# The first mixture of experts of a two-layer decoder, split four and twelve instead of eight and eight, with its constant terms gathered per token

## The chip, the cores and the metric

The kernel runs on one core of one Trainium2 chip. The metric is the device time of one execution in microseconds (us). The kernel before takes 634.27 us, the median of three runs (632.5 to 636.97). All times of stages below are microseconds from the start of the span of its profiled execution.

## The reference, cut to what matters

A decoder of two layers on 8 sequences of 256 tokens with 128 features (2048 tokens, 16 tiles of 128). Layer 0 is a gated scan, a cross attention of mLSTM kind and a mixture of 8 experts; layer 1 a causal scan, a cross attention and a second, different mixture. The change is in the first mixture:

```python
def _L0_ffn_ref(inputs, waff, W1, b1, W2, b2, affinity_threshold):
    num = jnp.einsum('bsd,ed->bse', inputs, waff)
    aff = num / (x_norm * w_norm[None, None, :] + 1e-09)
    cap = jnp.floor(S * jax.nn.sigmoid(aff.mean() - affinity_threshold)).astype(jnp.int32)
    tcr = jax.nn.one_hot(jnp.argmax(router_probs, axis=-1), E, dtype=inputs.dtype)
    ranks = jnp.argsort(jnp.argsort(-aff, axis=1), axis=1)
    dispatch = tcr * (ranks < cap)
    for each expert e:                       # a scan in the original
        xi = inputs * dispatch[..., e, None]
        out = out + gelu(xi @ W1[e] + b1[e]) @ W2[e] + b2[e]
```

A token is sent to one expert at most, and only if its rank among the 256 tokens of its sequence is below a cap that hangs on the mean over all affinities. The other seven experts (all eight for a dropped token) still add what they give for a zero input: gelu(b1[e]) @ W2[e] + b2[e]. G0 is the 8 x 128 table of gelu(b1[e]) @ W2[e].

## The kernel before

`build` writes five programs by hand, one for each engine's queue (SP, POOL, ACT, PE, DVE), joined by semaphores; an engine runs its instructions in the order of the code. An fp32 matrix product of the code stands in the trace as two matmul records (a slot's four hidden products as eight, the 32 products of G0 as 64).

Before the mixture. The front (0 to 57 us) loads, scans layer 0 and makes keys and values. Then TensorE makes G0 (L1199). The head loop (64.5 to 121.9) goes over 32 rows, 8 sequences by 4 heads; VectorE's `b_norm` of a sequence (L1770 the first of its instructions) stands in the second head of a later sequence, behind a power that POOL computes (L749).

Routing (121.9 to 161.6). The tokens' 16 tiles make 4 chunks of 4, and two parts of 8 tiles. TensorE turns the normalized tokens (`turn_xn`, L1091), multiplies them by the experts' rows (L1278); ScalarE copies the turns (L833) and squares the tokens (L923); POOL takes norms by a power (L754); VectorE makes affinities and the one-hot choice (L1850 on), TensorE prefix counts (`totals`, L1285), VectorE from them each token's row among the slots and each slot's expert (`places`, L1822 to L1843). POOL then sends tokens to their rows in DRAM by one indirect DMA a tile (L760). Affinities and one-hot are also turned (L1293) and copied for the ranks. VectorE makes `other_zeros`, for each expert the rows whose sum is what the other experts add, and `zero_out`, the sum for a dropped token, which SP stores at row C_ZERO. `keep_busy` (L1101) is ten matmuls on a scratch tile that feed nothing.

The slot loop (161.6 to 250.3). A part of 8 tiles needs 8 + 7 slots of 128 rows, in four groups of at most 4 slots; SP loads a group when all scatters of its part have landed (L620). TensorE's row of a slot is in the order: hidden product (L1345), turn of the next group, rank product of one tile (L1324, first 16 slots, one-hot rows by the turned affinities, 8 rows deep, fp32), down product of the slot ahead (L1357), and its bias product (L1358: ones by `other_zeros` of the slot's expert, 8 rows deep, fp32). ScalarE applies gelu (L968), VectorE copies the slot's first weights (`c_weights`), counts ranks (`count`) and copies a finished group's outputs (L1944), which SP stores (L630). VectorE's `rows_back` makes for each token the row to fetch: its own, or C_ZERO if dropped. POOL fetches token outputs by indirect DMA (L774): tiles 0 to 7 when the first part is stored, the others behind the last slot. SP also loads the rows `Va` of the next layer (L627) behind the last group's load.

Then comes layer 1: TensorE makes ten keys' worth of products for its cross attention (L1410), VectorE adds the fetched rows to the residual, POOL and VectorE normalize each chunk, TensorE turns it, ScalarE copies it (`d_copy`, L996).

## Time and profile before

| what | us |
|---|---|
| median of three runs | 634.27 (632.5 to 636.97) |
| profiled execution, its own time | 635.02 |
| its span | 633.1 |
| busy in the span: TensorE | 516.3 |
| VectorE | 352.9 |
| ScalarE | 250.9 |
| POOL | 228.5 |
| mean granted clock of TensorE | 0.90 |

The span is what the profiler sees from the first to the last instruction; 1.9 us of the execution's time lie around it. Busy time is summed over an engine's instructions. The granted clock is a share of full speed: 0.50 is 1.2 GHz and 1.00 is 2.4 GHz.

### The profile page before, as it was taken

How to read it: one execution, taken by the hardware profiler on the slowest of the kernel's cores; microseconds unless marked ns; L12 is line 12 of the kernel's file. 1: busy time of each engine (PE TensorE's matmuls, PEld its weight loads, DVE VectorE, ACT ScalarE, POOL GpSimd, SP SyncE). 2: the span in 40 equal slices, each digit the busy share in tenths (PEclk: the TensorE clock that was granted, in tenths of full speed). 3: DMA queues.
4: the chain of work that ended last, by engine and by line, in shares of the span. 5: the costliest groups of instructions: out<-in, count | busy, mean ns of one | idle time of the engine just before them, and what ended most of it. 6: DMA issues, size and time to landing. Idle time of an engine off the chain costs nothing.

```text
span 633.1 us, 13967 instructions
## 1 busy us (share of the span) xinstructions
PE 516.3 (82%) x5024; PEld 398.8 (63%) x5024; DVE 352.9 (56%) x1154; ACT 250.9 (40%) x548; POOL 228.5 (36%) x326
## 2 busy tenths in 40 slices
PE   3787998646999999878889999899868586899960
PEld 1456876534677898546656666666544476899950
DVE  3744478876434423566156666657553275656572
ACT  5745554422543454765414434334313123233310
POOL 5447087227400220711013333333227440517513
PEclk9998999955999999998999999999876597699985
DMA  9995000001683121101300111101102340145322
GB/s 297 267 329 172 0 2 1 2 0 38 161 50 54 33 57 31 36 2 57 147 1 1 19 20 18 10 10 19 18 8 48 116 76 18 51 114 146 90 71 79
DMA packets 120374, 42.21 MB, mean 67 GB/s; under 512 B 76946, under 2 KB 117780, under 8 KB 119572
## 3 DMA queue, kind: packets, MB, share of 16 engines
q1 hardware_dynamic: 117092, 34.83, 23.3%
q0 software_dynamic: 3072, 6.30, 3.5%
q8 instruction: 42, 0.69, 0.4%
q10 hardware_dynamic: 144, 0.20, 0.2%
q14 instruction: 24, 0.20, 0.1%
HBM read 24.14 MB, written 17.17 MB: 65 GB/s over the span
## 4 chain that ended last, share of the span: by engine, by line
PE 61%; DVE 18%; issue 6%; POOL 5%; ACT 5%; DMA 2%; DVEq 0%; POOLq 0%; ACTq 0%
PE bank L1592 8%; PE bank L1345 5%; PE bank L1410 5%; PE bank L1357 5%; PE bank L1453 4%; PE bank L1608 4%; PE bank L1515 3%; PE bank L1501 3%; DVE first_max_of L2074 3%; PE bank L1436 2%; POOL hv L749 2%; PE bank L1395 2%; PE bank L1358 2%; PE bank L1324 2%; PE bank L1456 1%
## 5 line engine op out<-in xcount | busy, mean ns | idle before, releaser
L797 POOL TENSOR_SCALAR_AFFINE_SELECT score_room<-score_room 128x256 f32<-128x256 f32 x128 | 48.2, 409 | 125.3 <-ACT score_room L1032 125.3
L1032 ACT ACTIVATE score_room<-bank 128x1152 f32<-128x1152 f32 (+1 forms) x43 | 48.3, 1123 | 104.8 <-PE bank L1504 104.8
L1592 PE MATMUL bank<-sel_room 128*128 128x128 f32 x424 | 62.3, 294 | 1.1 <-issue 1.0
L1592 PEld LDWEIGHTS bank<-sel_room 128*128 128x128 f32 x424 | 56.3, 207 | 3.4 <-issue 1.5
L968 ACT ACTIVATE h_room<-bank,scan_room 128x128 f32<-128x128 f32 x120 | 34.4, 370 | 46.4 <-PE bank L1345 46.4
L2061 DVE TENSOR_REDUCE first_max_of<-bank 128x3 f32<-128x384 f32 (+1 forms) x43 | 23.9, 556 | 51.6 <-PE bank L1456 51.6
L819 POOL DMA_INDIRECT w_room<-part_outputs,f_rows x32 | 31.2, 975 | 41.9 <-DMA part_outputs<-sel_room 33.0
L811 POOL DMA_INDIRECT part_rows<-XN,f_rows x32 | 31.5, 983 | 39.4 <-DVE f_rows L2024 31.2
L774 POOL DMA_INDIRECT XN<-slot_outputs,from_row x16 | 16.0, 1000 | 80.1 <-DVE from_row L1915 50.4
L1076 ACT ACTIVATE h_room<-bank 128x256 f32<-128x256 f32 x53 | 20.4, 384 | 56.5 <-PE bank L1592 56.5
L1608 PE MATMUL bank<-ctxT,h_room 128*128 x212 | 35.4, 292 | 6.6 <-DVE h_room L2128 6.3
L2074 DVE TENSOR_REDUCE first_max_of<-bank 128x3 f32<-128x768 f32 (+1 forms) x43 | 40.6, 943 | 0.0
L1345 PE MATMUL bank<-XNT,scan_room 128*128 128x128 f32 x240 | 34.7, 288 | 0.7 <-ACT XNT L956 0.7
L1608 PEld LDWEIGHTS bank<-ctxT,h_room 128*128 128x128 f32 x212 | 29.5, 202 | 8.6 <-issue 8.3
L1515 PE MATMUL bank<-score_room,v_room 128*32 128x128 f32 (+1 forms) x512 | 32.0, 375 | 3.5 <-POOL score_room L797 3.5
L2046 DVE COPY sel_room<-scan_room 128x512 f32 x53 | 23.1, 437 | 19.9 <-issue 18.0
L1357 PE MATMUL bank<-w_room,h_room 128*128 x240 | 33.3, 282 | 0.1
L1436 PE MATMUL bank<-neg_ij_b,ident_b 128*128 128x256 bf16 x128 | 21.4, 276 | 14.0 <-DVE first_max_of L2074 13.1
L2128 DVE TENSOR_TENSOR h_room<-bank,h_room 128x256 f32<-128x256 f32 x53 | 22.4, 423 | 18.3 <-ACT h_room L1076 10.3
L1357 PEld LDWEIGHTS bank<-w_room,h_room 128*128 128x128 f32 x240 | 29.1, 191 | 5.3 <-issue 5.3
L1501 PE MATMUL bank<-QM,w_room 32*128 32x256 f32 x256 | 31.6, 442 | 0.9 <-ACT score_room L1032 0.9
L1345 PEld LDWEIGHTS bank<-XNT,scan_room 128*128 128x128 f32 x240 | 29.0, 191 | 4.7 <-ACT XNT L956 0.9
(306 smaller groups left out, 1176.1 us busy)
## 6 DMA issues: line engine op xcount, KB each, us to landing
w_room<-in_w SPq DMA_DIRECT2D x2, 2048.0 KB, 11.4
part_outputs<-sel_room SPq DMA_DIRECT2D x11, 256.0 KB, 2.7
scan_room<-in_w SPq DMA_DIRECT2D x1, 2048.0 KB, 8.4
...
```

The source lines that it names most:

```text
L797: last = pool.affine_select(cells, cells, [[0, 2], [1, P]], ALU.is_ge, 0.0, base=0, channel_multiplier=-1)
L968: last = act.activation(hS[:, n % 2, k, :], ps[2 + n % 2][:, k * P:(k + 1) * P], ACT.Gelu, bias=b1_now[:, n % 2, k:k + 1])
L1032: act.activation(pT[:, v % RING, 0:n, :], banks(3, n)[:, :, 0:CUT], ACT.Exp, scale=-float(AD) ** -0.5).then_inc(e_p, 1)
L1345: last = pe.matmul(ps[2 + n % 2][:, k * P:(k + 1) * P], w1_now[:, n % 2, k * P:(k + 1) * P], xgT[:, g % C, i * P:(i + 1) * P], start=True, ...
L1357: pe.matmul(o, hS[:, n % 2, k, :], w2[:, bass.ds(e, 1), k, :], start=(k == 0), stop=False)
L1410: last = pe.matmul(bank[OW * j:OW * (j + 1), (g - 4 * q) * P:(g - 4 * q + 1) * P], w[:, g, :], tokens[:, j], start=True, stop=True)
L1436: pe.matmul(cells, ident_b[:], neg_ij_b[:].unsqueeze(1).to_broadcast([P, 2, P]), start=True, stop=False, skip_group_check=True)
L1501: pe.matmul(ps[3 + n % 3][:, 0:S], KT[rows, m, 0:P], QM[rows, m % AHEAD, :], start=True, stop=True)
L1515: last = pe.matmul(o, w, pT[:, n // 3 % RING, n % 3, i * S:CUT if i else S], start=(i == 0), stop=(i == 1))
L1592: last = pe.matmul(ps[n % 2][:, k * P:(k + 1) * P], w12_now[:, n % 2, k * P:(k + 1) * P], turned, start=True, stop=True)
L1608: last = pe.matmul(ps[3 + group % 2][:, (m % CT) * P:(m % CT + 1) * P], f_hS[:, n % 2, GH + k, :], w3[:, bass.ds(e, 1), k, :], start=(k == ...
L2074: dve.tensor_reduce(best[:, :, AD + 1], banks(0, n)[:, :, P:CUT], AX.X, ALU.max).then_inc(e_max, 1)
```

## The change

Names first. `C_PARTS` becomes 4 and 12 tiles (11 and 19 slots, 3 and 5 groups; 30 slots and 8 groups as before). `RANK_DELAY` moves the rank product of tile t into slot t + 3. For the ranks, `split` on VectorE cuts each affinity into three bf16 numbers that add up to it (`aff3`) and writes the one-hot three times (`oh3`), so that one bf16 product, 24 rows deep, takes the place of the fp32 one. The bias product goes out of the slots. In its place TensorE makes `others` in routing, for each expert the sum of the other experts' G0 rows and of all rows of b2, 8 x 128; SP stores it as a table in DRAM, POOL gathers a row of it for each token by the token's expert (`e_row`, 16 indirect DMAs), and VectorE adds it to the residual (`base_residual`) in slots 20 to 23. A dropped token fetches the G0 row of its expert, which SP stores behind each part's outputs.

Moved: the products of G0 from ahead of the head loop into routing, behind the first part's totals; `b_norm` from the second head to the third; POOL's power for `b_norm` ahead of its power for a chunk's normalization; VectorE's second affinities behind the first part's places; two of the four route turns into slots 1 and 2; the fetch, the sum and the normalization of chunk 0 into slots 25 and 28. `d_copy` of layer 1 waits for a store of slot outputs. Behind the last slot, POOL fetches twelve tiles, before eight.

```diff
-C_PARTS = (range(0, T // 2), range(T // 2, T))
-C_TILES = T // 2
-C_PART_SLOTS = C_TILES + E - 1
-C_PART_GROUPS = -(-C_PART_SLOTS // CT)
-C_SLOTS = len(C_PARTS) * C_PART_SLOTS
-C_GROUPS = len(C_PARTS) * C_PART_GROUPS
-C_ZERO = C_PART_SLOTS * P
+C_CUT = T // 4
+C_PARTS = (range(0, C_CUT), range(C_CUT, T))
+C_TILES = [len(part) for part in C_PARTS]
+C_PART_SLOTS = [n + E - 1 for n in C_TILES]
+C_PART_GROUPS = [-(-n // CT) for n in C_PART_SLOTS]
+C_SLOTS = sum(C_PART_SLOTS)
+C_GROUPS = sum(C_PART_GROUPS)
+C_ZERO = [n * P for n in C_PART_SLOTS]
...
-                if g == C_PART_GROUPS - 1:
-                    sp.wait_ge(c_zout, 1)
+                if g == C_PART_GROUPS[0] - 1:
+                    sp.wait_ge(c_z, 1)
+                    sp.dma_start(others_d, others[:]).then_inc(c_zrow, 16)
                     for h in range(len(C_PARTS)):
-                        sp.dma_start(y_d[h][C_ZERO:C_ZERO + 1], zero_out[0:1, :]).then_inc(c_zrow, 16)
+                        sp.dma_start(y_d[h][C_ZERO[h]:C_ZERO[h] + E], G0[:]).then_inc(c_zrow, 16)
...
+            def norm_of_part(h):
+
+                at = slice(C_PARTS[h].start, C_PARTS[h].stop)
+                pool.wait_ge(c_sq, C_PARTS[h].stop)
+                pool.tensor_tensor(xnm[:, at], xsq[:, at], power[:, 1:2].to_broadcast([P, C_TILES[h]]), ALU.pow).then_inc(pow_done, 1)
...
+                if b == B - 1:
+                    rstd_of(EARLY)
+                    norm_of_part(0)
+                pool.wait_ge(pow_asked, b + 1)
+                pool.tensor_tensor(hv[:], hv2[:], power[:, 0:1].to_broadcast([P, 2 * NH]), ALU.pow).then_inc(pow_done, 1)
                 if chunk_behind(b + 1) is not None:
                     rstd_of(chunk_behind(b + 1))
-                if b == B - 1:
-                    rstd_of(EARLY)
-                pool.wait_ge(pow_asked, b + 1)
...
-                pool.tensor_tensor(xnm[:, at], xsq[:, at], power[:, 1:2].to_broadcast([P, C_TILES]), ALU.pow).then_inc(pow_done, 1)
-
             pool.wait_ge(c_zero, 16 * len(C_PARTS))
             for h, part in enumerate(C_PARTS):
                 pool.wait_ge(c_rows, h + 1)
                 for t in part:
                     pool.indirect_dma_start(out=xg_d[h], out_offset=bass.IndirectOffsetOnAxis(ap=to_row[:, t:t + 1], axis=0),
                                             in_=XN[:, t, :], in_offset=None).then_inc(c_sent[h], 16)
...
-            pool.wait_ge(c_zrow, 16 * len(C_PARTS))
+            pool.wait_ge(c_zrow, 16 * (1 + len(C_PARTS)))
+            pool.wait_ge(c_split, len(C_PARTS))
+            for h, part in enumerate(C_PARTS):
+                pool.wait_ge(c_sent[h], 16 * C_TILES[h])
+                for t in part:
+                    pool.indirect_dma_start(out=XN[:, t, :], out_offset=None, in_=others_d,
+                                            in_offset=bass.IndirectOffsetOnAxis(ap=e_row[:, t:t + 1], axis=0)).then_inc(token_back[t // CT], 16)
+            early = C_CUT // CT
             slots_are_stored(0)
-            for c in range(2):
+            for c in range(early):
+                pool.wait_ge(c_badd, c + 1)
                 fetch_tokens(c, range(CT))
...
             slots_are_stored(1)
-            for c in range(2):
-                fetch_tokens(c + 2, range(CT - 1))
-                rstd_of(c)
-                fetch_tokens(c + 2, range(CT - 1, CT))
-            for c in range(2, C):
-                scale_and_offset(c)
+            pool.wait_ge(c_badd, C)
+            fetch_tokens(early, range(CT))
+            for c in range(early, C):
+                if c + 1 < C:
+                    fetch_tokens(c + 1, range(CT - 1))
+                if c < 2:
+                    rstd_of(c)
+                else:
+                    scale_and_offset(c)
+                if c + 1 < C:
+                    fetch_tokens(c + 1, range(CT - 1, CT))
...
+                if layer == 3:
+                    act.wait_ge(slot_stored[C_GROUPS - C + c], 16)
...
-                for src, bank in ((aff, 6), (oh, 7)):
+                for src, bank in zip((aff3, oh3), ROUTE_BANK[c]):
                     for i in range(CT):
-                        last = pe.transpose(ps[bank][0:E, i * P:(i + 1) * P], src[:, c * CT + i, :], ident)
+                        last = pe.matmul(ps[bank][0:3 * E, i * P:(i + 1) * P], src[:, c * CT + i].rearrange("p a e -> p (a e)"), ident_b[:],
+                                         start=True, stop=True)
                 last.then_inc(c_turn, 1)
 
             pe.wait_ge(b_dec, R)
             pe.wait_ge(b_ct, R)
-            turn_xn(0)
-            turn_xn(1)
+            for c in range(C_CUT // CT):
+                turn_xn(c)
             affinities(0)
-            turn_xn(2)
             totals(0)
-            pe.wait_ge(b_num, 2 * B - 1)
+            pe.wait_ge(c_gb, 1)
+            pe.wait_ge(s_w2, 16)
+            for e in range(E):
+                for k in range(FK):
+                    last = pe.matmul(ps[5][0:E, 0:D], gz[:, e, k, :], w2[:, e, k, :], start=(e == 0 and k == 0),
+                                     stop=(e == E - 1 and k == FK - 1))
+            last.then_inc(c_g0, 1)
+            for c in range(C_CUT // CT, C):
+                turn_xn(c)
+            affinities(1)
+            pe.wait_ge(c_g0c, 1)
+            pe.matmul(ps[2][0:E, 0:D], not_own[:], G0[:], start=True, stop=False)
+            pe.matmul(ps[2][0:E, 0:D], ones[0:E, 0:E], col("b2")[0:E, :], start=False, stop=True).then_inc(c_mean, 1)
             turn_routes(0)
-            turn_xn(3)
-            affinities(1)
-            turn_routes(1)
             totals(1)
             pe.wait_ge(c_sum, 1)
-            pe.matmul(ps[2][:, 0:1], ones[:], asum[:], start=True, stop=True).then_inc(c_mean, 1)
-            pe.wait_ge(c_others, 1)
-            pe.matmul(ps[3][0:1, 0:D], ones[0:E, 0:1], every_zero[:], start=True, stop=True).then_inc(c_zsum, 1)
-            turn_routes(2)
-            turn_routes(3)
+            pe.matmul(ps[3][:, 0:1], ones[:], asum[:], start=True, stop=True).then_inc(c_mean, 1)
...
                 for k in range(FK):
-                    pe.matmul(o, hS[:, n % 2, k, :], w2[:, bass.ds(e, 1), k, :], start=(k == 0), stop=False)
-                pe.matmul(o, ones[0:E, :], other_zeros[:, bass.ds(e, 1), :], start=False, stop=True).then_inc(c_y, 1)
+                    last = pe.matmul(o, hS[:, n % 2, k, :], w2[:, bass.ds(e, 1), k, :], start=(k == 0), stop=(k == FK - 1))
+                last.then_inc(c_y, 1)
 
...
                     if i == 0 and g + 1 < C_GROUPS:
                         c_turn_group(g + 1)
-                if n < T:
-                    ranks(n)
-                if n == 1:
-                    pe.wait_ge(c_turned, C)
+                if n in (1, 2):
+                    if n == 1:
+                        pe.wait_ge(c_expert, 2)
+                    turn_routes(n + 1)
+                if 0 <= n - RANK_DELAY < T:
+                    ranks(n - RANK_DELAY)
                 if n >= 1:
                     c_down(n - 1)
...
-                if h == 1 and b >= 2:
+                if h == 2 and b >= 2:
                     b_norm(b - 2)
...
+            def split(h):
+
+                n = C_TILES[h]
+                part = slice(C_PARTS[h].start, C_PARTS[h].stop)
+                high, mid, low = (aff3[:, part, i, :] for i in range(3))
+                dve.tensor_copy(oh3[:, part], oh[:, part].unsqueeze(2).to_broadcast([P, n, 3, E]))
+                link(dve.tensor_copy(high, aff[:, part]))
+                link(dve.tensor_tensor(den[:, part], aff[:, part], high, ALU.subtract))
+                link(dve.tensor_copy(mid, den[:, part]))
+                dve.tensor_tensor(low, den[:, part], mid, ALU.subtract)
+                link(dve.tensor_scalar(e_row_f[:, part], pm[:, part], -1.0, float(E), ALU.mult, ALU.add))
+                dve.tensor_copy(e_row[:, part], e_row_f[:, part]).then_inc(c_split, 1)
+
             affinities(0)
+            b_norm(B - 1)
+            dve.wait_ge(b_num, 2 * B)
+            norm_stats(EARLY + 1)
+            places(0)
+            norm_apply(EARLY)
             norm_apply(EARLY + 1)
-            places(0)
-            affinities(1)
-            dve.tensor_reduce(asum[:], aff[:], AX.XY, ALU.add).then_inc(c_sum, 1)
-            link(dve.tensor_scalar(not_own[:], ident[0:E, 0:E], -1.0, 1.0, ALU.mult, ALU.add))
-            dve.tensor_tensor(every_zero[:], G0[:], col("b2")[0:E, :], ALU.add)
-            link(dve.tensor_tensor(other_zeros, G0[:].unsqueeze(1).to_broadcast([E, E, D]),
-                                   not_own[:].unsqueeze(2).to_broadcast([E, E, D]), ALU.mult))
-            dve.tensor_tensor(other_zeros, other_zeros, col("b2")[0:E, :].unsqueeze(1).to_broadcast([E, E, D]), ALU.add).then_inc(c_others, 1)
-            places(1)
-            dve.wait_ge(c_mean, 1)
-            dve.scalar_tensor_tensor(out=zc[:], in0=ps[2][:, 0:1], scalar=1.0 / (T * P * E), in1=col("thr"),
-                                     op0=ALU.mult, op1=ALU.subtract).then_inc(c_z, 1)
-            dve.wait_ge(c_zsum, 1)
-            dve.tensor_copy(zero_out[0:1, :], ps[3][0:1, 0:D]).then_inc(c_zout, 1)
-            dve.wait_ge(c_sig, 1)
-            link(dve.tensor_scalar(cap[:], sg[:], float(S), 4.0, ALU.mult, ALU.max))
-            link(dve.tensor_scalar(cap[:], cap[:], float(S), None, ALU.min))
-
+            split(0)
+            dve.wait_ge(c_g0, 1)
+            dve.tensor_copy(G0[:], ps[5][0:E, 0:D]).then_inc(c_g0c, 1)
...
+            affinities(1)
+            dve.tensor_reduce(asum[:], aff[:], AX.XY, ALU.add).then_inc(c_sum, 1)
+            dve.wait_ge(c_mean, 1)
+            dve.tensor_copy(others[:], ps[2][0:E, 0:D]).then_inc(c_z, 1)
+            dve.wait_ge(c_mean, 2)
+            dve.scalar_tensor_tensor(out=zc[:], in0=ps[3][:, 0:1], scalar=1.0 / (T * P * E), in1=col("thr"),
+                                     op0=ALU.mult, op1=ALU.subtract).then_inc(c_z, 1)
+            split(1)
+            places(1)
+            dve.wait_ge(c_sig, 1)
+            link(dve.tensor_scalar(cap[:], sg[:], float(S), 4.0, ALU.mult, ALU.max))
+            link(dve.tensor_scalar(cap[:], cap[:], float(S), None, ALU.min))
...
+            def base_residual(c):
+                dve.wait_ge(token_back[c], 16 * CT)
+                ch = X[:, c * CT:(c + 1) * CT, :]
+                dve.tensor_tensor(ch, XN[:, c * CT:(c + 1) * CT, :], ch, ALU.add).then_inc(c_badd, 1)
...
+                if 0 <= c < C:
+                    base_residual(c)
+                for c in range(early):
+                    if n == C_SLOTS - 5 + c:
+                        d_stats(3, c)
+                    if n == C_SLOTS - 2 + c:
+                        d_norm(3, c)
```

TensorE's row from the last values of the head loop on, through routing; names are tile and operands, x is a count of instructions. Before:

```order
L1258 MATMUL bank<-const,h_room 128x128 x4
L1091 MATMUL bank<-const,XN 128x128 x8
L1278 MATMUL bank<-small,XNT 128x8 x8
L1091 MATMUL bank<-const,XN 128x128 x4
L1285 MATMUL bank<-oh,const 128x64
L1286 MATMUL bank<-oh,ones 128x64
L1293 MATMUL bank<-const,aff 8x128 x4
L1293 MATMUL bank<-const,oh 8x128 x4
L1091 MATMUL bank<-const,XN 128x128 x4
L1278 MATMUL bank<-small,XNT 128x8 x8
```

And after the change:

```order
L1284 MATMUL bank<-const,h_room 128x128 x4
L1128 MATMUL bank<-const,XN 128x128 x4
L1304 MATMUL bank<-small,XNT 128x8 x4
L1311 MATMUL bank<-oh,const 128x32
L1312 MATMUL bank<-oh,ones 128x32
L1334 MATMUL bank<-w_room,gz 8x128 x32
L1128 MATMUL bank<-const,XN 128x128 x12
L1304 MATMUL bank<-small,XNT 128x8 x12
L1341 MATMUL bank<-G,not_own 8x128
L1342 MATMUL bank<-small,ones 8x128
L1320 MATMUL bank<-ident_b,aff 24x128 x4
L1320 MATMUL bank<-ident_b,oh 24x128 x4
```

One chunk, not two, stands ahead of the first part's totals; G0 (L1334) stands behind them and ahead of the turns of the other twelve tiles, and the route turns are 24 rows high.

TensorE's row in the slot loop, from a down product to the next. Before:

```order
L1357 MATMUL bank<-w_room,h_room 128x128
L1358 ISA
L1358 MATMUL bank<-sel_room,ones 128x128
L1345 MATMUL bank<-XNT,scan_room 128x128 x4
L1324 MATMUL bank<-sel_room,h_room 128x256
L1351 TENSOR_LOAD expert_of
L1351 ISA x2
L1357 ISA
```

And after the change:

```order
L1387 MATMUL bank<-w_room,h_room 128x128
L1375 MATMUL bank<-XNT,scan_room 128x128 x4
L1363 MATMUL bank<-const,score_room 128x128 x4
L1355 MATMUL bank<-sel_room,h_room 128x256
L1381 TENSOR_LOAD expert_of
L1381 ISA x2
L1387 ISA
```

The bias product is gone; the rank product (L1355) stands where it stood, and the slot shown also has the next group's turn (L1363).

POOL's row from the last power of the head loop on. Before:

```order
L749 TENSOR_TENSOR hv<-hv,power 128x8
L689 TENSOR_TENSOR rstd<-vareps,power 128x4
L754 TENSOR_TENSOR xnm<-xsq,power 128x8 x2
L760 DMA slot_rows<-XN,to_row 1920x128 x16
L763 MEMSET v_room 128x32
L764 MEMSET v_room 128x256
L774 DMA XN<-slot_outputs,from_row 128x128 x11
L689 TENSOR_TENSOR rstd<-vareps,power 128x4
L774 DMA XN<-slot_outputs,from_row 128x128 x4
```

And after the change:

```order
L760 TENSOR_TENSOR xnm<-xsq,power 128x4
L769 TENSOR_TENSOR hv<-hv,power 128x8
L704 TENSOR_TENSOR rstd<-vareps,power 128x4
L777 DMA slot_rows<-XN,to_row 1408x128 x4
L760 TENSOR_TENSOR xnm<-xsq,power 128x12
L777 DMA slot_rows<-XN,to_row 2432x128 x12
L782 MEMSET v_room 128x32
L783 MEMSET v_room 128x256
L802 DMA XN<-other_outputs,e_row 128x128 x16
L794 DMA XN<-slot_outputs,from_row 128x128 x4
L704 TENSOR_TENSOR rstd<-vareps,power 128x4
L794 DMA XN<-slot_outputs,from_row 128x128 x7
```

The first norms are taken ahead of the last power of the head loop, the sixteen gathers (L802) stand between the scatters and the first fetch, and four fetches, not eight, stand ahead of the last slot's.

## Rows read from the trace of the kernel before

**Rows 1.** Windows by stage: us, busy PE, PEld, DVE, ACT, POOL; clock, DMA, GB/s

```profile
54.00:58.00 4.00, 4.00 (x22) 3.78 (x23) 3.75 (x10) 3.09 (x8) 0.99 (x2) 0.60 0.48 131
64.50:121.90 57.40, 49.62 (x422) 41.18 (x422) 42.85 (x126) 27.31 (x73) 28.84 (x25) 1.00 0.00 1
121.90:161.60 39.70, 23.28 (x109) 16.22 (x106) 25.85 (x104) 14.60 (x47) 20.11 (x19) 0.57 0.12 37
161.60:212.20 50.60, 50.60 (x320) 39.72 (x320) 21.38 (x100) 21.17 (x69) 4.36 (x6) 1.00 0.54 68
```

**Rows 2.** Chain that ended last, in order of time: start, us, what

```profile
57.44 7.08 PE bank L1199 x64
...
65.30 0.27 PE bank L1229
...
66.45 0.11 PE bank L1229
...
170.26 1.09 PE bank L1345 x8
171.35 0.62 PE bank L1324 x2
171.97 1.09 PE bank L1357 x8
173.06 0.41 PE bank L1358 x2
...
217.17 0.89 PE bank L1357 x8
```

**Rows 3.** Timeline of VectorE: start, us, line, operation; in brackets idle before

```profile
58.68 0.17 DVE L1747 COPY wsum<-bank 128x8 f32<-128x8 f32 x1
...
135.15 0.23 DVE L1850 TENSOR_TENSOR den<-xnm,wn 128x64 f32<-128x64 f32 x1 [2.72 <-POOL xnm L754]
...
137.52 0.23 DVE L1814 TENSOR_TENSOR oh<-pri,pm 128x64 f32<-128x64 f32 x1
...
151.40 0.21 DVE L1822 COPY scan_room<-bank 128x64 f32<-128x64 f32 x1
...
155.62 0.17 DVE L1843 CAST expert_of<-expert_f 128x15 int32<-128x15 f32 x1
```

**Rows 4.** Waits of VectorE, 64 to 132 us: sum, pieces, longest

```profile
DVE hq L1770 <- POOL hv L749: 7.0, 8, 1.7
```

**Rows 5.** Timeline of POOL

```profile
125.75 1.01 POOL L689 TENSOR_TENSOR rstd<-vareps,power 128x4 f32<-128x4 f32 x1 [2.85 <-DVE vareps L1634]
...
143.93 1.64 POOL L754 TENSOR_TENSOR xnm<-xsq,power 128x8 f32<-128x8 f32 x1 [8.81 <-ACT sqj L923]
...
253.16 0.95 POOL L774 DMA_INDIRECT XN<-slot_outputs,from_row  x1 [25.73 <-DMA slot_outputs<-XNT]
```

**Rows 6.** Timeline of ScalarE

```profile
122.49 0.60 ACT L833 ACTIVATE XNT<-bank 128x512 f32<-128x512 f32 x1 [1.18 <-PE bank L1091]
...
124.71 0.60 ACT L833 ACTIVATE XNT<-bank 128x512 f32<-128x512 f32 x1
...
268.08 0.59 ACT L996 ACTIVATE XNT<-bank 128x512 f32<-128x512 f32 x1
```

**Rows 7.** Timeline of TensorE

```profile
156.72 3.74 PE L1101 MATMUL bank<-warm,ident_b 128*128 128x512 bf16 x10
161.59 1.16 PE L1345 MATMUL bank<-XNT,scan_room 128*128 128x128 f32 x8 [0.69 <-ACT XNT L956]
...
250.31 9.59 PE L1410 MATMUL bank<-ctxT,aw 128*32 128x128 f32 x320 [0.65 <-DVE XNT L1944]
```

**Rows 8.** POOL's groups of instructions, 120 to 290 us: busy, mean ns, idle before

```profile
L774 POOL DMA_INDIRECT XN<-slot_outputs,from_row x16 | 16.0, 1000 | 80.1 <-DVE from_row L1915 50.4 <-DMA slot_outputs<-XNT 25.7 <-issue 4.0
L760 POOL DMA_INDIRECT slot_rows<-XN,to_row x16 | 15.9, 995 | 4.8 <-issue 4.8
```

**Rows 9.** SP's queue: start, us until done, transfers

```profile
169.64 21.71 SPq L627 DMA_DIRECT2D v_room<-v_rows  x8
```

178 lines of the change are left out of this document (91 added, 87 removed).

## The prediction, made before the changed kernel ran

> **What bounds the kernel now.** I read the table by stage first. In the first mixture's slot loop TensorE is busy without a gap (50.60 of 50.60 us), and in the head loop ahead of it for 49.62 of 57.40 us; the stage between them, routing, is the opposite: TensorE works 23.28 of 39.70 us and its mean granted clock is 0.57 [rows 1]. So the slot loop is priced by TensorE's instructions, and routing by its chain of waits. The chain of work that ended last then tells what one slot costs. With a rank product in it: hidden product 1.09, rank 0.62, down product 1.09, bias product 0.41, together 3.21; without a rank the down product takes 0.89 [rows 2], together 2.39. The 0.20 that the down product gains without a rank in front of it, and that the hidden product (same count and shape) pays behind a bias product, I read as the price of going from an 8-row product to a 128-row one. The change takes both 8-row fp32 products out of the slot, so both go with it.
>
> **G0 leaves the front.** The 64 matmuls that make G0 take 7.08 us on the chain, and the heads' first matmul stands at 65.30 [rows 2]. Without them it waits for VectorE's copy of wsum, which ends at 58.85 [rows 3]: start at 58.95, a gain of 6.35.
>
> **b_norm one head later.** VectorE waits 7.0 us in eight pieces for POOL's power [rows 4]; six of them stand inside the head loop, an even share of which is 5.2. The change puts a third multiply of the same kind in front of each, where two stand now. Gain between nothing (TensorE, busy 49.62 of 57.40, becomes the limit) and 5.2; I take 2.5.
>
> **Routing, on the old time axis.** A part of four tiles needs only one power of four columns, which POOL can do right after rstd at 125.75; the four-column one takes 1.01, the eight-column one 1.64 [rows 5]. VectorE's affinities of the first part thus start near 127.9 instead of 135.15; the nine steps took 2.6 for 64 columns [rows 3], for 32 I take 2.2, so 130.1, and TensorE's totals end at 131.1. Then G0 stands in TensorE's queue, in front of the turns of chunks 1 to 3, where VectorE still has other work: it is hidden from VectorE, but not from ScalarE. At the full clock G0 takes 7.1, at half 14.2. For most of routing the engine stood at 1.2 GHz, after waiting more than working [rows 1]. In the stretch before G0 (keys and values) it fell to that level too and came back to 2.4 GHz within one run of matmuls: from 54 to 58 TensorE is busy all the time at a mean of 0.60 [rows 1], so 3.2 of these 4 us ran at half the clock. I take the same for G0, in which half of 3.2 is lost: 8.7, so G0 ends at 139.8. What is late next: the three chunks' copies and squares on ScalarE, 2.22 each (122.49 to 124.71) [rows 6], so 147.1 with the first turn; POOL's power of twelve columns, 2.3 by the two rows above, 149.4; affinities of 96 columns, 3.1, 152.5; totals and the sum, 2.1, 154.6. In TensorE's queue stand the route turn (0.8), ten warming matmuls (3.7) [rows 7], the group's turn and its copy (1.0): first hidden product at 160.2, against 161.59 before [rows 7]. VectorE splits the second part meanwhile (seven steps of some 0.25) and finds places: 4.4 for 64 columns [rows 3], 5.0 for 96, done at 161.6.
>
> **The slot loop.** Before, the first four slots take 161.59 to 173.47, that is 11.9: three times 3.21 and a start-up of 2.2 [rows 2, 7]. After, no rank stands in them (RANK_DELAY is 3; the first comes in slot 3), but the wait for the places and two route turns: four times 1.78 and 2.2, so 9.3, and slot 4 begins at 169.5 instead of 173.47: gain 4.0, routing's 1.4 in it. From there to the last copy the kernel before needs 76.8 (to 250.27) [rows 7]. After: hidden and down product 0.89 each, 1.78 a slot; a bf16 product of 256 columns takes 0.11 [rows 2] where the fp32 one took 0.62. Whether 24 rows pay the two changes of row count as 8 do is shown nowhere: 0.11 or 0.51, and I take 0.42, nearer to the 8-row case. 15 slots with a rank at 2.20, 11 without at 1.78, six group turns of four matmuls at 0.11, the last down product and copy 1.55: 56.8, a gain of 20.0.
>
> **What the loop now waits for.** POOL needs 1.29 for one indirect DMA (15.9 busy and 4.8 of issue for 16) [rows 8]. The second part's places come at 160.5, its twelve scatters last to 176, and its first group, landed and loaded near 180.3, is wanted at slot 8 near 179.5: 1 us. SP issues the eight loads of Va only behind that; they kept it for 21.71 [rows 9], and the stores of slot outputs queue behind them, so near 203. VectorE's copy of group 4 needs the first store, in slot 20 near 206: nothing to 3, I take 1. POOL's sixteen gathers from the table of zero outputs run from 177 to 198, before slot 20 adds them. The fetch of chunk 0 waits for the first part's stores and for that add, and is wanted in slot 25: about 9.3 us later for four issues and a landing near 8; with the stats of chunk 0 in VectorE's row, another 1. Sum 3, bounds 0 and 8.
>
> **Costed at nothing.** The first part's split and G0's copy on VectorE lie in its wait for the second power (to 149.4), not_own in the front's wait for the gates, TensorE's two products for the other experts' bias ahead of the second totals, SP's three small stores ahead of the second part's loads. ScalarE's new wait for the store of the last four groups, ahead of its copies in the next layer, is over 2.9 behind the loop, when it still copies keys. Without their cover the first two cost some 3, the others under 1 each.
>
> **The tail.** The last twelve rather than eight tiles are fetched after the loop, four more issues, 5.1. They have cover. After the loop TensorE makes ten keys for 9.59, and the first fetch starts 2.9 behind the loop's end [rows 5, 7]. Chunk 0 is normalized inside the loop now. Chunk 1 (four issues, landing, stats, power, apply) is ready 14.0 behind the end; its copy came at 268.08, which is 17.8 [rows 6]. Cover gone, the excess would be paid whole; I cost it at nothing, bound 4.
>
> **Sum.** 6.35 + 2.5 + 4.0 + 20.0 - 3.0 = 29.9. The profiled execution took 635.02 (span 633.1 and 1.9 around it), so 605.1 for the same execution. It stood 0.75 above the median of 634.27; forecast 604.5.
>
> **A rule that speaks against it.** The grouped rows of POOL show indirect DMAs of a mean 1000 ns and of 995 ns [rows 8]: eight of the former run in the slot loop, where VectorE copies weights in each slot, the latter mostly ahead of it. The Trainium skill, SBUF — State Buffer, sections "SBUF: two separate sides" and "A bandwidth-pool intuition that's wrong", says that an fp32 copy of VectorE from SBUF to SBUF locks GpSimd out of a port it needs for writing descriptors, and gives 620 ns alone against 3100 ns beside such a copy. By that figure sixteen gathers would take 40 us more (an estimate from that page), by the rows about nothing; the trace does not agree with the price here.
>
> **Rivals.**
> *G0 stays at half speed.* For: from 121.9 to 161.6 the clock is 0.57 on the whole, with 23.28 us of TensorE's work in it [rows 1]. Against: the rise between 54 and 58, within one run of matmuls without a gap, as G0 is. It ends 5.5 later, everything behind it too: 610.
> *The loop is held by the second part's transfers.* For: SP's order puts Va and then all stores behind twelve scatters; sixteen gathers share the DMA queues with Va. Against: four output buffers. At the bound of 8 for the stalls and with the tail's 4 it is 613.5. That 24-row products cost more than I take adds 1.4.
> *POOL is the bound (slower than before).* Sixteen gathers stand ahead of every fetch in POOL's queue. The room for them is from 177 to slot 23 near 212, 35 us, 2.2 each. Every 0.1 us above that costs the loop 1.6; to use up the 30 and come out 1% slower each would have to take 4.5. Then 641 or more. Rows show 1.29. The rule of the Trainium skill above (SBUF — State Buffer) names such a mechanism.
> *The fetch behind the loop sets the end.* For: twelve tiles instead of eight, and the next layer needs all. Against: 3.8 of slack on the first chunk that waits. With the whole 17.8 of cover gone it is 622.
> On the good side: 0.11 per rank (5 less), no stalls (3), the whole of b_norm (2.7): 594.
>
> **How the numbers follow.** Forecast 0.50; G0 at half speed 0.22; transfers 0.18; good side, below 598, 0.05; fetch behind the loop 0.03; POOL the bound 0.02. For 8 in 10 the range takes in the forecast's own, both large rivals and most of the good side: 594 to 615. Measured runs tell about 1% from no change, 6.3 us; only POOL as the bound is slower, and a small part of the fetch and the transfers ends within it: faster 0.95, same 0.03, slower 0.02.
>
> **What would show it.** In the profile of the change: the heads' first matmul at about 59; G0 on TensorE behind the totals, 8 to 9 us long, with the clock rising in it; the first hidden product near 151 (160.2 less 8.85); slots of 2.2 with a rank and 1.8 without, TensorE without a gap; the last output copy near 220.5; the twelve fetches behind it without a wait by TensorE longer than before. Wrong it would be if slots stay above 2.5, if TensorE waits for a DMA in slots 8 or 20 to 25 for more than 3 us together, or if ScalarE waits for token rows in the next layer.

## The result, and the profile after

The changed kernel takes 610.82 us, the median of four runs (609.6 to 616.88); the kernel before, on the same chip, 635.62 (632.5 to 638.16). The ratio is 0.9636, 95% interval 0.9568 to 0.9704: faster by 24.8. The forecast was 604.5 in a range of 594 to 615, so a gain of 29.9. The sign and the slot loop came as forecast; some 5 to 6 us of the gain did not come. Runs over 1.5% above the fastest of the same comparison are left out of a ratio, which concerns two runs of one kernel below.

The profiled execution is the slowest of the four, 616.88 with a span of 615.1. The changed kernel was run twice more among the experiments below, so there are three profiles of it. Marks of the timelines, each stage from the mark ahead of it:

| stage | before | forecast | first profile | second | third |
|---|---|---|---|---|---|
| start to the heads' first matmul | 65.30 | 58.95 | 58.88 | 58.72 | 58.62 |
| to the last turn of head values | 56.06 | 53.56 | 55.95 | 56.02 | 56.01 |
| to the first hidden product | 40.23 | 38.84 | 39.86 | 39.66 | 39.63 |
| slot loop, to the first key product | 88.72 | 69.1 | 69.59 | 68.81 | 69.63 |
| from there to the end of the span | 382.79 | 382.79 | 390.82 | 381.49 | 384.61 |
| span | 633.1 | 603.2 | 615.1 | 604.7 | 608.5 |

The forecast column is the prediction's own sum, set against the profile of before: the head loop less 2.5, routing less 1.4, 4.0 less 1.4 of slots 0 to 3 and 20.0 less 3.0 in the slot loop. Up to the loop's end the three profiles lie 2.8 to 3.8 behind the forecast (223.2 to 224.3 against 220.45), nearly all of it in the head loop and in routing. Behind the loop's end the same kernel differs by 9.3 from one execution to the next.

The windows by stage of the changed kernel, in the columns of [rows 1]: head loop, routing, G0 within routing, slot loop.

```profile
58.80:115.40 56.60, 50.23 (x417) 41.53 (x418) 42.96 (x126) 27.26 (x72) 34.43 (x30) 0.97 0.03 8
115.40:154.70 39.30, 25.57 (x158) 18.88 (x156) 25.91 (x117) 12.58 (x43) 12.59 (x11) 0.70 0.09 27
123.50:133.00 9.50, 9.50 (x65) 6.76 (x64) 8.28 (x43) 0.00 (x0) 4.16 (x4) 0.73 0.04 14
154.70:224.30 69.60, 65.91 (x542) 60.38 (x542) 38.35 (x156) 40.52 (x132) 31.66 (x34) 1.00 0.60 90
```

Routing's mean clock is 0.70 where it was 0.57, and the mean over G0 is 0.73, neither at the full clock nor at half. The slot loop is 19 us shorter, and TensorE has small gaps in it now.

Its timeline of TensorE, the lines that the forecast spoke of (start, length, what; in brackets the idle time before it):

```profile
58.88 0.27 PE L1255 MATMUL bank<-gp,sel_room 96*128 96x256 bf16 x1 [1.29 <-DVE wsum L1780]
...
123.47 9.64 PE L1334 MATMUL bank<-w_room,gz 128*8 128x128 f32 x64
133.04 1.09 PE L1128 MATMUL bank<-const,XN 128*128 128x128 f32 x8
...
149.08 0.60 PE L1320 MATMUL bank<-ident_b,aff 128*24 128x128 bf16 x4 [1.71 <-DVE e_row L1912]
...
150.44 3.12 PE L1138 MATMUL bank<-warm,ident_b 128*128 128x512 bf16 x9 [0.33 <-issue]
...
154.69 1.16 PE L1375 MATMUL bank<-XNT,scan_room 128*128 128x128 f32 x8 [0.69 <-ACT XNT L989]
...
203.70 1.13 PE L1375 MATMUL bank<-XNT,scan_room 128*128 128x128 f32 x8 [0.34 <-issue]
...
214.57 1.13 PE L1375 MATMUL bank<-XNT,scan_room 128*128 128x128 f32 x8 [1.17 <-issue]
```

The heads start where they should, G0 takes 9.6 and not 8.7, the second route turn waits 1.71 for VectorE, the first hidden product comes at 154.69 where about 151 was forecast, and the loop's later part has two small waits ahead of hidden products. (A third one, 0.52 for the last gelu, stands ahead of its last down product.)

The chain of work in the slot loop, one slot with a rank product and one without:

```profile
175.25 0.21 PE bank L1355
175.46 1.09 PE bank L1387 x8
176.55 0.89 PE bank L1375 x8
...
205.92 0.89 PE bank L1375 x8
206.81 0.89 PE bank L1387 x8
```

With a rank 0.21, 1.09 and 0.89, together 2.19 (forecast 2.20); without 0.89 and 0.89, 1.78 (forecast 1.78).

### The profile page after: what moved, and what is told of

Same layout as the page of the kernel before. It is cut to its first block, busy times and chain, and to the rows that moved or that the text cites. A ratio compares the mean times of both kernels' runs of the same rounds, so it can differ in the third digit from the quotient of the medians.

```text
span 615.1 us, 13829 instructions
## 1 busy us (share of the span) xinstructions
PE 495.1 (80%) x4946; PEld 383.8 (62%) x4950; DVE 355.5 (58%) x1169; ACT 251.1 (41%) x548; POOL 243.6 (40%) x342
## 4 chain that ended last, share of the span: by engine, by line
PE 62%; DVE 17%; ACT 6%; issue 6%; POOL 4%; DMA 3%; DVEq 0%; SPq 0%; POOLq 0%; ACTq 0%
PE bank L1624 7%; PE bank L1442 5%; PE bank L1387 5%; PE bank L1375 4%; PE bank L1485 4%; PE bank L1640 4%; PE bank L1547 4%; PE bank L1533 3%; PE bank L1468 3%; DVE first_max_of L2136 3%; PE bank L1427 3%; PE bank L1334 2%; PE bank L1259 2%; PE bank L1488 1%; PE bank L1556 1%
## 5 line engine op out<-in xcount | busy, mean ns | idle before, releaser
L1624 PE MATMUL bank<-sel_room 128*128 128x128 f32 x424 | 60.5, 288 | 0.9 <-issue 0.7
L1624 PEld LDWEIGHTS bank<-sel_room 128*128 128x128 f32 x424 | 54.2, 200 | 3.4 <-issue 1.3
L1003 ACT ACTIVATE h_room<-bank,scan_room 128x128 f32<-128x128 f32 x120 | 34.3, 366 | 25.5 <-PE bank L1375 24.8
L1547 PE MATMUL bank<-score_room,v_room 128*32 128x128 f32 (+1 forms) x512 | 33.3, 387 | 3.5 <-POOL score_room L832 3.5
L1375 PE MATMUL bank<-XNT,scan_room 128*128 128x128 f32 x240 | 32.0, 276 | 2.2 <-issue 1.5
L794 POOL DMA_INDIRECT XN<-slot_outputs,from_row x16 | 16.2, 1016 | 32.3 <-DVE X L1979 15.6
```

What stands on the lines that cost most here:

```text
L1003: last = act.activation(hS[:, n % 2, k, :], ps[2 + n % 2][:, k * P:(k + 1) * P], ACT.Gelu, bias=b1_now[:, n % 2, k:k + 1])
L1375: last = pe.matmul(ps[2 + n % 2][:, k * P:(k + 1) * P], w1_now[:, n % 2, k * P:(k + 1) * P], xgT[:, g % C, i * P:(i + 1) * P], start=True, ...
L1547: last = pe.matmul(o, w, pT[:, n // 3 % RING, n % 3, i * S:CUT if i else S], start=(i == 0), stop=(i == 1))
L1624: last = pe.matmul(ps[n % 2][:, k * P:(k + 1) * P], w12_now[:, n % 2, k * P:(k + 1) * P], turned, start=True, stop=True)
```

## The experiments

All are made from the changed kernel by one edit and timed beside the kernel before. Over all its 16 runs the changed kernel's median is 610.4 (606.55 to 616.88), so a difference of about 1 us between two kernels is not to be told here; the stages of a profile are sharper.

### The changed kernel again

No edit.

> The changed kernel once more, for a second profile and more times. In its first profile the stretch from the first key product behind the slot loop to the 306.85 mark (a wide reduce of the cross attention) took 82.6 us against 78.4 before, and the next but one stretch 63.9 against 59.2, both at a lower mean granted clock. Theory A (chance of one execution): in this profile the two stretches come back to 78 to 80 and 59 to 60 us, and the time is 609 to 611. Theory B (a cost of the change): both come again within 1 us, and the time stays at 611 or more.

Measured: 609.0 (606.55 to 615.63), ratio 0.9614 (0.9574 to 0.9654). Theory A: from the first key product to the same wide reduce it is 78.1 now, 78.4 before, 82.6 in the first profile; the other stretch that the expectation speaks of is 58.1, 59.2 and 63.8. (A third profile, below, has 80.0 and 61.2.) What differs is the clock: the four gate products of the next layer (six matmuls of 128 x 512 each) take 2.84 at the full clock, and 4.3 to 5.4 where it fell. The windows behind the slot loop, first of the first profile, then of this one:

```profile
224.30:615.00 390.70, 315.83 (x3679) 239.96 (x3682) 216.07 (x649) 134.88 (x223) 134.81 (x217) 0.88 0.20 49
```

```profile
223.20:604.60 381.40, 307.13 (x3682) 235.97 (x3682) 216.24 (x649) 134.26 (x223) 135.01 (x217) 0.91 0.20 50
```

The work is the same; TensorE's busy time differs by 8.7 and the mean clock is 0.88 against 0.91.

### b_norm back in the second head

```diff
-                if h == 2 and b >= 2:
+                if h == 1 and b >= 2:
                     b_norm(b - 2)
...
-                    k = r - (NH * (BC * c + 3) + 2)
+                    k = r - (NH * (BC * c + 3) + 1)
```

> The changed kernel with b_norm back in the second head. Theory A (TensorE and ScalarE set the pace of the head loop, the move only takes away a wait that was hidden): the time stays within 1 us of the changed kernel, VectorE's wait for POOL's power in the head loop is back to about 6 us, and the head loop is still 56 to 57 us long. Theory B (the term of 2.5 of the prediction is right, and something else ate it): 2 to 3 us slower than the changed kernel, the head loop 59 us.

Measured: 610.31 (609.15 to 614.23). As to the time and the head loop's length, 55.99 against 55.95 to 56.02 with the move, that is theory A. The wait itself does what it should. VectorE's row for it, up to 116 us, changed kernel, then this one (sum, pieces, longest; the one piece left in the changed kernel stands behind the last head):

```profile
DVE hq L1801 <- POOL hv L769: 1.7, 1, 1.7
```

```profile
DVE hq L1801 <- POOL hv L769: 4.6, 6, 0.9
```

And the chain's shares by line in the head loop, again changed kernel, then this one:

```profile
by line: PE bank L1259 16.5%; PE bank L1275 13.2%; DVE score_room L1811 9.8%; issue 7.8%; PE bank L1260 7.6%; PE bank L1255 5.3%; DVE hh L1802 3.7%; POOL hv L769 2.9%; DVE XN L1674 2.6%; DVE hq L1801 2.6%; ACT h_room L968 2.5%; PE bank L128
```

```profile
by line: POOL hv L769 20.8%; DVE score_room L1811 10.2%; issue 9.0%; PE bank L1259 6.1%; DVE hq L1794 5.4%; DVE hh L1792 5.4%; DVE hv L1795 5.4%; DVE hh L1802 5.1%; DVE hq L1801 4.7%; DVE XN L1674 3.8%; DVE stats L1658 3.0%; PE bank L1260 2
```

With the move POOL's power falls from a fifth of the chain to 3%, and TensorE's score and value products (L1259, L1275) take its place. TensorE's chain is shorter than POOL's, though, as TensorE's last value products show, first of the kernel before, then of the changed kernel, of this one, and of the next one (the move, with G0 in front):

```profile
119.14 1.52 PE L1249 MATMUL bank<-score_room,v_room 128*64 128x256 f32 x16 [1.87 <-DVE score_room L1780]
```

```profile
111.39 2.74 PE L1275 MATMUL bank<-score_room,v_room 128*64 128x256 f32 x16 [1.95 <-DVE score_room L1811]
```

```profile
113.10 1.52 PE L1275 MATMUL bank<-score_room,v_room 128*64 128x256 f32 x16 [1.87 <-DVE score_room L1811]
```

```profile
118.72 1.64 PE L1286 MATMUL bank<-score_room,v_room 128*64 128x256 f32 x16 [1.94 <-DVE score_room L1817]
```

Counted from the heads' first matmul they start at 53.8 before and 53.8 here, but at 52.5 with the move: it gained 1.3. Then they take 2.74 to 2.83 in the changed kernel's three profiles, where the clock has fallen (0.63 to 0.69 from 112 to 116; 1.00 here), and that takes the 1.3 back. VectorE and POOL keep a part of it: the power of twelve columns starts 82.4 behind the heads here, 81.5 to 81.6 with the move, the first hidden product 96.3 and 95.6 to 95.8. The medians cannot tell so little.

### G0 back ahead of the heads

```diff
+            pe.wait_ge(a_add, C)
...
+                    last = pe.matmul(A_OUT[0:E, 0:D], gz[:, e, k, :], w2[:, e, k, :], start=(e == 0 and k == 0),
+                                     stop=(e == E - 1 and k == FK - 1))
...
-                    last = pe.matmul(ps[5][0:E, 0:D], gz[:, e, k, :], w2[:, e, k, :], start=(e == 0 and k == 0),
-                                     stop=(e == E - 1 and k == FK - 1))
...
-            dve.tensor_copy(G0[:], ps[5][0:E, 0:D]).then_inc(c_g0c, 1)
```

The new products stand ahead of the head loop, the old ones stood behind `totals(0)`; VectorE's copy of G0 moves to the front with them.

> The changed kernel with G0's products back ahead of the head loop. Theory A (in routing G0 stands in the chain, because the turns of twelve tiles queue behind it on TensorE): heads start 6.4 later, the power of twelve columns starts 4.5 earlier after the heads than in the changed kernel (bounded by VectorE's normalized tokens at 131.3 there), so the time is 1 to 3 us longer than the changed kernel's. Theory B (G0 in routing is hidden behind other work, as the prediction's 6.35 takes it): 5.5 to 6.5 us longer.

Measured: 613.68 (609.63 to 617.79), so 3 to 5 slower than the changed kernel. Heads start at 66.22, 7.3 to 7.6 later. The twelve-column power comes 77.3 behind the heads' first matmul instead of 81.5 to 81.6, so 4.3 nearer, by its number the 4.5 of theory A. But only 3.0 to 3.2 of that lie in routing, behind the last turn of head values; 1.1 to 1.2 lie in the head loop, which is 54.83 long here, since its last value products take 1.64 (above). And from the power to the first hidden product it takes 15.2 instead of 14.2, so that product is 4.0 to 4.4 later. Neither theory's number: the move is worth some 4, a third less than the 6.35 of theory B. Its window of routing and two lines of TensorE's timeline:

```profile
121.70:158.70 37.00, 21.37 (x96) 16.20 (x94) 26.03 (x116) 12.58 (x43) 14.06 (x13) 0.52 0.10 29
```

```profile
137.80 2.01 PE L1128 MATMUL bank<-const,XN 128*128 128x128 f32 x8 [6.03 <-DVE XN L1678]
...
153.04 4.45 PE L1138 MATMUL bank<-warm,ident_b 128*128 128x512 bf16 x10
```

Without G0 in it TensorE waits 6 us in routing at one place, has a mean clock of 0.52 there, and turns eight tiles in 2.01; right behind G0 the same turns take 1.09 (133.04 above), and ten warming matmuls 3.1 to 3.5 instead of 4.45.

### The second route turn in slot 0

```diff
             pe.matmul(ps[3][:, 0:1], ones[:], asum[:], start=True, stop=True).then_inc(c_mean, 1)
-            turn_routes(1)
             keep_busy(ps[0], 10)
...
-                if n in (1, 2):
+                if n in (0, 1, 2):
```

The second part of the edit stands on TensorE and, for the copies, on ScalarE, which copies only the first chunk's turns ahead of the loop.

> The changed kernel with the second route turn (chunk 1) and its copies moved from ahead of the warming matmuls into slot 0. Theory A (that turn waits for VectorE's split of the second part and holds TensorE's queue, which the prediction left out): the first hidden product comes 2 to 3 us earlier against the power of twelve columns, and the time falls by 1 to 2.5, since two copies of 0.6 stand ahead of the first gelu. Theory B (the start is set by VectorE's places or ScalarE): no change within 1 us.

Measured: 609.34 (607.6 to 615.98): no difference, which by the time is theory B. The first hidden product does come 1.5 earlier against the power of twelve columns (12.7 instead of 14.2), less than theory A had, and the loop is 72.26 long, 2.6 to 3.5 more. Where it goes, in TensorE's timeline:

```profile
158.96 1.81 PE L1385 MATMUL bank<-w_room,h_room 128*128 x8 [2.07 <-ACT h_room L1002]
160.56 1.91 PE L1373 MATMUL bank<-XNT,scan_room 128*128 128x128 f32 x8
```

ScalarE's two copies stand ahead of the first gelu, TensorE waits 2.07 for it where it waited 0.80, and the next products run at half the clock (1.81 and 1.91; 1.15 and 1.06 in the changed kernel).

### Warming matmuls on both sides of that turn

```diff
+            keep_busy(ps[0], 5)
             turn_routes(1)
-            keep_busy(ps[0], 10)
+            keep_busy(ps[0], 5)
```

> The changed kernel with five of the ten warming matmuls moved ahead of the second route turn, so that they fill TensorE's wait for VectorE's split. Theory A (that wait of 1.7 us is on the path to the first slot): first hidden product 1.3 to 1.7 earlier against the power of twelve columns, and, other than with the turn in slot 0, nothing given back, since the clock is kept up and ScalarE's copies stay ahead of the loop: 1 to 1.5 us faster. Theory B (ScalarE's copies of that turn become the last thing the first slot waits for): under 0.5.

Measured: 611.24 (609.67 to 614.63): not faster. The first hidden product is 0.8 nearer to the power (13.3) and not 1.3 to 1.7, since the first five warming matmuls ran at half the clock and took 2.29. The loop is 70.34 long, with a wait of 1.36 where the changed kernel's profiles have 0.19 to 0.61. Its cause is in VectorE's timeline, in its copy of the fifth group's outputs, which the weights of the next slot stand behind:

```profile
202.83 0.69 DVE L2027 COPY XNT<-bank 128x512 f32<-128x512 f32 x1 [0.62 <-DMA slot_outputs<-XNT]
```

The copy reuses the first group's buffer and waits for its store, which SP issued at 198.16, behind the eight loads of Va. In the changed kernel SP issued it at 197.50, and the copy ran at 202.23 without a wait. So the wait for the split was on the path, but taking it away is worth less than 1 us, and here a store took that back.

### A product of 8 rows, and of 128 rows, behind each down product

```diff
-                    last = pe.matmul(o, hS[:, n % 2, k, :], w2[:, bass.ds(e, 1), k, :], start=(k == 0), stop=(k == FK - 1))
-                last.then_inc(c_y, 1)
+                    pe.matmul(o, hS[:, n % 2, k, :], w2[:, bass.ds(e, 1), k, :], start=(k == 0), stop=False)
+                pe.matmul(o, ones[0:E, :], zero_row[0:E, :], start=False, stop=True).then_inc(c_y, 1)
```

In the second kernel the last line is `pe.matmul(o, ones[:, :], zero_row[:, :], ...)`.

> The changed kernel with an fp32 product of 8 rows put back behind each down product; its right side is a tile of zeros, so the outputs stay the same. Theory A (the prediction: the product costs 0.41 by itself and 0.20 more on the hidden product behind it, 0.61 in each of 30 slots): 18 us slower than the changed kernel, slots with a rank 2.8 long. Theory B (only its columns cost, as for a 128-row product of the same shape, 0.22): 6 to 7 us slower, slots with a rank 2.4.

> As the run with the 8-row product of zeros, but with all 128 rows (128 rows of ones by 128 rows of zeros; the outputs stay the same): the same count of products and columns, no change of the row count between neighbours. Theory A (the price lies in going from 128 rows to 8 and back): 6 to 8 us slower than the changed kernel, 0.22 to 0.26 a slot. Theory B (any extra product of its own costs 0.61): 18 us slower, as with 8 rows.

Measured: 623.53 (621.45 to 625.73) with 8 rows, 613.22 (612.72 to 621.09) with 128. The chain in the slot loop, with 8 rows:

```profile
183.61 0.21 PE bank L1355
183.82 1.09 PE bank L1387 x8
184.91 0.41 PE bank L1388 x2
185.32 1.09 PE bank L1375 x8
```

and with 128 rows:

```profile
182.92 0.21 PE bank L1355
183.13 1.09 PE bank L1387 x8
184.22 0.22 PE bank L1388 x2
184.44 0.89 PE bank L1375 x8
```

A slot with a rank is 2.80 and 2.41 long, against 2.19 without either: 0.61 for the 8-row product and 0.22 for the 128-row one. Theory A for both, in the slot. The whole is smaller than 30 times that for 8 rows, or 18: the loop is 84.4 long, 15 more than the changed kernel's. TensorE's waits of 0.34, 1.17 and 0.52 are gone in it, as the longer slots cover them, and the first four slots, which wait for ScalarE, pay 1.5 together instead of 2.4. The median is 13 to 14.5 up. The loop with 128 rows is 74.3, 5 more, and the median some 3 up, where theory A had 6 to 8.

### Parts of eight and eight

```diff
-C_CUT = T // 4
+C_CUT = T // 2
```

> The changed kernel with parts of eight and eight tiles, all else as it is. Theory A (the cut at four brings the first part's totals, and with them G0, 3 us earlier on TensorE, and that is what the first slot waits for; the shorter second power and affinities give 1 back): first hidden product about 2 later, the time 1 to 4 us longer than the changed kernel's. Theory B (the start waits for the affinities of all 16 tiles anyway, and the even cut makes the second part's steps shorter): no slower, first hidden product up to 1 earlier.

Measured: 608.51 (606.27 to 611.28), ratio 0.9586 (0.9549 to 0.9623): theory B, not slower, and with more at the first slot than the 1 us it had. From the heads' first matmul to the first hidden product it takes 92.2, where the changed kernel takes 95.6 to 95.8: chunk 1 belongs to the first part now, so the second route turn waits for nothing. The loop then gives it back, 72.0. TensorE's longest wait in it (another, of 0.64, stands at 212.63), and VectorE's row ahead of it:

```profile
217.04 1.13 PE L1375 MATMUL bank<-XNT,scan_room 128*128 128x128 f32 x8 [2.39 <-issue]
```

```profile
213.62 0.69 DVE L1985 TENSOR_TENSOR X<-XN,X 128x512 f32<-128x512 f32 x1 [1.09 <-DMA XN<-slot_outputs,from_row]
...
216.42 0.43 DVE L1957 COPY scan_room<-w_room 128x512 f32 x1 [0.58 <-issue]
```

With the even cut two chunks are fetched and summed inside the loop. VectorE waits 1.09 for the second chunk's rows, then makes its sum and statistics, and the weights of the next slot (L1957), which TensorE's hidden product needs, stand behind all of it.

### Chunk 0's work in pieces

```diff
-                    if n == C_SLOTS - 5 + c:
-                        d_stats(3, c)
-                    if n == C_SLOTS - 2 + c:
-                        d_norm(3, c)
+                    if n == C_SLOTS - 5:
+                        c_residual(c)
+                    if n == C_SLOTS - 4:
+                        dve.wait_ge(c_acc, c + 1)
+                        tile_stats(c * CT, (c + 1) * CT)
+                    if n == C_SLOTS - 3:
+                        chunk_variance(c)
+                    if n == C_SLOTS:
+                        d_norm(3, c)
```

> The changed kernel, cut at four, with chunk 0's sum, statistics, variance and normalization in pieces over slots 25, 26, 27 and behind the last weights. Theory A (TensorE's idle piece of 1.0 to 1.2 us ahead of the hidden product near the 214 mark is the wait for weights that VectorE copies behind those statistics): that piece is gone or under 0.3, the loop 68 to 68.5 us long, the time 1 us shorter than the changed kernel's at most. Theory B (the piece has another cause, named only as issue by the profile): it stays.

Measured: 609.88 (603.46 to 617.54) over six runs; without the two longest, 607.0, ratio 0.9548 (0.9479 to 0.9618). The changed kernel's own runs spread as far (606.55 to 616.88), so as to the time no difference can be told. As to the cause, theory A: the wait of 1.17 near 214 is gone and the loop is 68.58 long. What stood behind that wait in the changed kernel is in VectorE's timeline:

```profile
211.12 0.69 DVE L1985 TENSOR_TENSOR X<-XN,X 128x512 f32<-128x512 f32 x1
211.85 0.87 DVE L1658 BATCH_NORM_STATS2 stats<-X 128x6 f32<-128x128 f32 x4
...
213.93 0.43 DVE L1957 COPY scan_room<-w_room 128x512 f32 x1 [0.59 <-ACT h_room L1003]
```

The hidden product starts at 214.57, right behind the weights' copy and that of the bias behind it. The profile gives this wait to issue, since it has no releaser for it.

### The even cut, with one chunk in the loop and in pieces

The edit above, and `C_CUT = T // 2` with `early = 1` on POOL and VectorE, so that only chunk 0 is summed inside the loop.

> The changed kernel with parts of eight and eight tiles, chunk 0 alone summed inside the loop, and that work of VectorE in pieces: sum in slot 25, statistics in 26, variance in 27, normalization behind the last weights. Theory A (the even cut brings the first slot 3.5 us nearer to the heads, as its own run showed, and lost that again because VectorE's weights for a slot queued behind sum and statistics of two chunks): the loop is 68 to 69.5 us long instead of 72.0, heads to first key product 160.5 to 162, time 605 to 607. Theory B (the loop with the even cut is longer for another reason, such as stores and fetches): loop still over 71 us, time as with the even cut alone, 608 to 609.

> The version with the even cut and chunk 0's work in pieces, once more, beside the changed kernel on the same chip. Theory A (it is 3 us shorter, by the stretch from heads to the first key product, 161.5 against 164.5): its median is 2.5 to 4 below the changed kernel's of the same call. Theory B (the first difference was chance of the clock): within 1.5.

> The changed kernel a third time, beside the version with the even cut. Theory A (what the prediction missed lies ahead of the slot loop's end, and the stretch behind it costs what it cost before): first key product at 223 to 225, the rest 381 to 386 us long. Theory B (the change costs something behind the loop): the rest over 387 again, as in its first profile.

Measured: 605.64 (602.49 to 611.18) the first time and 606.96 (602.98 to 610.09) the second, where the changed kernel, beside it, took 610.48 (610.21 to 616.43). Over 12 and 16 runs the medians are 606.8 and 610.4. Theory A both times; in the second, beside it, 3.5 under the changed kernel. Ratios to the kernel before are 0.956 (0.9499 to 0.9622) and 0.9572 (0.9528 to 0.9617). From the heads to the first key product it takes 161.5 and 160.3, against 164.5 to 165.4; the loop is 68.0 and 68.1. This version beats both kernels. That the cut and not the pieces alone gives the 3.5 shows in the stages, from the heads to the first key product; the times of the run with the pieces alone are too wide apart to tell it. The third run of the changed kernel bears on the stretch behind the loop: first key product at 223.89 and 384.61 behind it, theory A.

## Why the prediction came out as it did

**G0 out of the front: right.** 65.30 went to 58.88, a gain of 6.42 for 6.35. In routing it took 9.64, not 8.7, for the clock rose later in it than between 54 and 58 in [rows 1] (mean 0.73 over it). The run with G0 in front shows what the whole move is worth: some 4 at the first hidden product. Of the rest 2.0 to 2.2 go in routing, since TensorE's queue holds the turns of twelve tiles behind G0; the sum had that cost in its routing chain, 0.9 short in size. The other 1.1 to 1.2 go at the head loop's end, where the last value products take 2.74 to 2.83 with G0 in routing and 1.64 with it in front; that the sum did not have.

**b_norm: wrong, the step that failed.** The sum took 2.5 between the bounds of nothing and 5.2, and the head loop's length did not move, 56.06 to 55.95. Two things stand in the place of the 2.5. The path gained 1.3 (the last value products start 52.5 behind the heads' first matmul instead of 53.8): VectorE's wait is gone, and TensorE, busy 49.62 of 57.40 in [rows 1], is then the next chain, which is the lower bound's reason. And those last products run at about half the clock in the changed kernel, 2.74 to 2.83 instead of 1.52, which took the 1.3 back; a price of the clock here is not in the sum. That they end where they ended before is chance: in two other profiles with the move and with G0 in routing they take 1.52, but there the heads' first products had run at half the clock. Why the clock falls at the loop's end with the move and G0 in routing, and not with b_norm back, no run shows. A wait of 7.0 in [rows 4] says how long VectorE stood, not what the path gains; six of its eight pieces, those inside the head loop before, come to 4.5 and not to 5.2.

**Routing: right but for two terms, together 0.8 to 1.0.** G0's 0.9 is one. The other is the split of the second part, which the prediction ran beside TensorE "meanwhile": the second route turn needs it, and stood 1.71 for it. A part of both came back: the warming matmuls behind that turn took 3.1 to 3.5 instead of 3.7, and the first part's totals ended 8.6 behind the last turn of head values, where the sum has 9.7, since VectorE and POOL kept what b_norm had gained. POOL's power took 2.30, as forecast. The two runs that took the wait away got nothing for it. That TensorE had waited more than worked in routing before is misread: by [rows 1] it worked 23.28 of 39.70.

**The slot loop: right, and for the reason given.** 69.1 was forecast, 69.59, 68.81 and 69.63 came. The choice that mattered, that a product of 8 rows costs its neighbour 0.20 beside its own 0.41, is shown by the pair of runs: with 128 rows the same product costs 0.22 and its neighbour nothing. The Trainium skill, TensorE: Matmul & The Clock Gate, section "Why this matters for your kernels", says that a single matmul of 32 rows takes the time of one of 128 rows. No run here has one of 32 rows; for 8 rows, between products of 128 rows, the trace does not agree, 0.41 against 0.22, and 0.20 more on the one behind. The rank product of 24 rows takes 0.21, and the down product behind it 1.09 instead of 0.89, so 0.41 for the 0.42 that was taken between 0.11 and 0.51.

**Stalls: 1.5 for 3.** In the changed kernel's three profiles no slot waited for a transfer. Two waits, both for VectorE, are left, in the first profile 0.34 where the zero outputs' sum begins in slot 20, and 1.17 behind chunk 0's statistics, which the prediction had as 1. Its other 2 (first group of the second part, first store, chunk 0's fetch) did not show there, but the first store's was close: in the run with warming matmuls on both sides of the turn it came, 0.62 on VectorE and 1.36 on TensorE. The sum left out two small things. A rank product stands in slot 3, so slots 0 to 3 took 9.67 for 9.3; and the last down product waits 0.52 for its gelu, where before the bias product of the slot ahead filled most of that. One reason given for the rival is off: the profile's page has POOL's indirect DMAs in another queue (q0) than SP's loads (q1). What they share is the 16 DMA engines; the gathers landed 4.0 to 4.9 behind their issue, the scatters ahead of Va 2.2.

**POOL as the bound: not so.** POOL's groups of instructions in the changed kernel from 165 on (busy, mean ns, idle before):

```profile
L794 POOL DMA_INDIRECT XN<-slot_outputs,from_row x16 | 16.2, 1016 | 32.3 <-DVE X L1979 15.6 <-DMA slot_outputs<-XNT 12.7 <-issue 4.0
L802 POOL DMA_INDIRECT XN<-other_outputs,e_row x16 | 15.4, 961 | 4.6 <-issue 4.6
```

The gathers take POOL 961 ns in the mean, beside VectorE's copies of weights in every slot; the last one starts at 187.71, and POOL then waits 15.6 for VectorE's sum. The Trainium skill, SBUF — State Buffer, section "A bandwidth-pool intuition that's wrong", has some 3100 ns for a DMA that POOL issues beside such a copy; the trace does not agree.

**G0 at half speed, 610: the number came close, the mechanism did not.** At half the clock G0 would have taken 14.2 by the prediction's own price; it took 9.64.

**The tail: right as to waits.** TensorE's waits in the next layer are those of before (2.22, then 0.71 and 1.75 ahead of the turns and gate products), and ScalarE waited for no token rows. The length behind the first key product is 381.49, 384.61 and 390.82 in three profiles of the changed kernel, 382.79 in the one of before, and 378.93 to 390.82, 384.3 in the mean, over the 13 profiles of all versions of it. Whether the change adds 1 or 2 us there, or none, is not settled: one profile of before does not tell.

**The sum.** Of the 6.3 between forecast and median, 3.3 lie ahead of the loop's end: 2.5 in the head loop (1.2 that b_norm's term was too large, the rest by the clock) and 0.8 to 1.0 in routing. The other 3 lie behind the loop, in a stretch where one kernel's executions lie 9.3 apart by the clock.

**The cut of four and twelve** was not singled out in the sum, which let the first part's early start carry routing. The even cut does as well, and with one chunk in the loop better by 3.5: a small first part only helps if something waits for its end, and the first slot waits for the affinities of all 16 tiles in either case.
